# State-space scan of a decoder layer: eight state pairs of the second chunk are weighed straight behind their own scan

## The diff under test

In the second chunk each pair is weighed by VectorE right behind its own scan, ahead of the next scan, so the gate and the residual of the first chunk each stand behind one product less than they did among the same scans. The last pair is scanned in two halves by channel; GpSimd weighs the first half, VectorE the second. TensorE adds a pair of the second chunk up before it turns the drive three steps on. GpSimd's small work is put elsewhere: the second `u` at (0, 3) instead of (0, 4), the scaling of (0, 7) at (0, 2), that of (1, 1) behind the weighing at (0, 6), the carried states 4 at (0, 7), the `pick_q` constants behind the last pair. `pack_wo` goes to another bank and stands ahead of a drive.

```diff
-        POOL_WEIGHS = {(0, 1), (0, 4), (0, 6), (0, 7), (1, 0), (1, 1), (1, 2), (1, 3), (1, 4), (1, 5), (1, 6)}
+        POOL_WEIGHS = {(0, 1), (0, 4), (0, 6), (0, 7), (1, 0), (1, 1), (1, 2), (1, 3), (1, 4), (1, 5), (1, 6), (1, 7)}
+        WEIGHED_AT_ONCE = {(1, p) for p in range(0, PAIRS)}
...
# GpSimd
-            CARRY_AT = {(0, 5): (0, 2), (0, 6): (4,), (0, 7): (6,)}
-            SCALE_AT = {(0, p): ((0, p + SCALE_AHEAD),) for p in range(SCALE_AHEAD)} | {(0, 5): ((1, 0), (1, 1))}
+            CARRY_AT = {(0, 5): (0, 2), (0, 7): (4, 6)}
+            SCALE_AT = {(0, 0): ((0, 4),), (0, 1): ((0, 5),), (0, 2): ((0, 6), (0, 7)), (0, 5): ((1, 0),)}
             for s in order:
-                if back(*s):
+                if s in WEIGHED_AT_ONCE and s != order[-1]:
+                    pool.wait_ge(weighed.sem, weighed.at(s))
+                elif back(*s):
                     pool.wait_ge(weighed.sem, weighed.at(back(*s)))
...
                 if s == (0, 3):
                     second_dt()
-                if s == (0, 4):
                     second_u()
                 for of in SCALE_AT.get(s, ()):
                     scale_turned(*of)
-                if s in POOL_WEIGHS:
+                if s == order[-1]:
+                    weigh_last_half()
+                elif s in POOL_WEIGHS:
                     weigh_second(*s)
+                if s == (0, 6):
+                    scale_turned(1, 1)
...
                 if s == (1, 3):
-                    picks_q()
-                if s == (1, 5):
                     low_rows.by(pool.memset(k_stack[0:64, :, :].bitcast(FP32)[:, :, 0:CH // 2], 0.0), "k")
...
+            picks_q()
             first_key_rest()
             first_key_parts()
# VectorE
             for s in order[1:]:
-                if nxt(*s):
+                if nxt(*s) == order[-1]:
+                    scan_last(0)
+                    scan_last(1)
+                elif nxt(*s):
                     scan(*nxt(*s))
                 if nxt(*s, 2) and nxt(*s, 2)[0] == 1:
                     continue_state(nxt(*s, 2)[1])
-                weigh(*s)
+                if s not in WEIGHED_AT_ONCE:
+                    weigh(*s)
                 if s == (1, 0):
                     gate_y(0)
                 if s == (1, 3):
                     residual1(0)
+                if nxt(*s) in WEIGHED_AT_ONCE:
+                    weigh(*nxt(*s))
# TensorE
             for s in order:
-                if s == (1, 5):
-                    project_kv(0)
-                if nxt(*s, 3):
+                if s == (0, 2):
+                    pack_wo()
+                behind = s in WEIGHED_AT_ONCE and s != (1, 0)
+                if nxt(*s, 3) and not behind:
                     drive(*nxt(*s, 3))
                 if s == (0, 3):
                     turn_second()
-                if s == (0, 2):
-                    pack_wo()
-                if s == (1, 4):
-                    pe.wait_ge(packed.sem, packed.at("wo"))
-                sum_states(*s)
+                if s == order[-1]:
+                    sum_last()
+                else:
+                    sum_states(*s)
+                if nxt(*s, 3) and behind:
+                    drive(*nxt(*s, 3))
+                if s == (1, 5):
+                    project_kv(0)
```

More of the change, by code:

```diff
@@ L340, in decoder_kernel @@
         carry = sig("carry", range(0, PAIRS, 2))
-        scanned = sig("scanned", ["d0"] + order)
-        weighed = sig("weighed", order + ["last"])
+        scanned = sig("scanned", ["d0"] + order[:-1] + ["last_d0", order[-1]])
+        weighed = sig("weighed", order)
         pool_weighed = sig("pool_weighed", [s for s in order if s in POOL_WEIGHS])
@@ L511, in _ @@
                 stack(sp, "k2", 0, of_q, k2_stack[:, :, 0:SK])
-            sp.wait_ge(weighed.sem, weighed.at("last"))
+            states_read(sp, *order[-1])
             sp.dma_start(w1[:, C_RING - 1, :], w1_d[:, C_RING - 1, :]).then_inc(ffn_in, 16)
@@ L653, in weigh_second, with weigh_last_half @@
                                                    c_wide[:, k % C_RING, 1, :].unsqueeze(1).to_broadcast([P, DT, CH]), ALU.mult), (c, p))
+            def weigh_last_half():
+                k = order.index(order[-1])
+                c_landed(pool, *order[-1])
+                pool.wait_ge(scanned.sem, scanned.at("last_d0"))
+                place_free(pool, *order[-1])
+                flat = lambda ap: ap.rearrange("p n t -> p (n t)")
+                pool_weighed.by(pool.tensor_tensor(flat(wy[:, k % W_RING, 0, :, :]), flat(hs[:, PAIRS - 1, 0, :, :]), flat(c_wide[:, k % C_RING, :, :]), ALU.mult),
+                                order[-1])
             def second_dt():
@@ L676, in first_key_rest @@
             def first_key_rest():
-                pool.wait_ge(weighed.sem, weighed.at("last"))
+                pool.wait_ge(weighed.sem, weighed.at(order[-1]))
                 pool.wait_ge(k0_sb.sem, k0_sb.at("k0"))
@@ L943, in _ @@
                     both = mats[:, MAT_AT["wo1"].start:MAT_AT["wo2"].stop].rearrange("p (a w e) -> p a w e", a=2, e=D)[:, :, 0:2, :]
-                    packed.by(nc.scalar.copy(both, ps[:, 6, :].rearrange("p (a w e) -> p a w e", a=2, w=2)), "wo")
+                    packed.by(nc.scalar.copy(both, ps[:, 4, :].rearrange("p (a w e) -> p a w e", a=2, w=2)), "wo")
                 if s == (1, 4):
@@ L1208, in scan, with scan_last @@
                                                         driven, 0.0, ALU.mult, ALU.add), (c, p))
+            def scan_last(d):
+                c, p = order[-1]
+                if d == 0:
+                    dve.wait_ge(decay.sem, decay.at((c, p)))
+                    dve.wait_ge(continued.sem, continued.at(p))
+                flat = lambda ap: ap.rearrange("p n t -> p (n t)")
+                scanned.by(nc.vector.tensor_tensor_scan(flat(hs[:, p, d, :, :]), flat(dA[:, order.index((c, p)) % DA_RING, d, :, :]),
+                                                        ps[:, drive_bank(p) + d, :], 0.0, ALU.mult, ALU.add), (c, p) if d else "last_d0")
             def continue_state(p):
@@ L1221, in weigh @@
                 w, h, wide = wy[:, k % W_RING, :, :, :], hs[:, p, :, :, :], c_wide[:, k % C_RING, :, :]
[L1222 to L1225, removed]
+                if (c, p) == order[-1]:
+                    flat = lambda ap: ap.rearrange("p n t -> p (n t)")
+                    weighed.by(nc.vector.tensor_tensor(flat(w[:, 1, :, :]), flat(h[:, 1, :, :]), flat(wide), ALU.mult), (c, p))
+                elif (c, p) in POOL_WEIGHS:
+                    weighed.by(nc.vector.tensor_tensor(w[:, :, 0, :], h[:, :, 0, :], wide[:, 0, :].unsqueeze(1).to_broadcast([P, DT, CH]), ALU.mult), (c, p))
                 else:
@@ L1710, in sum_states @@
                         pe.wait_ge(pool_weighed.sem, pool_weighed.at((c, p)))
-                    if n and (c, p) == order[-1]:
-                        pe.wait_ge(weighed.sem, weighed.at("last"))
                     last = mm(two(ps[:, 5, :]), ident[:, :], wy[:, order.index((c, p)) % W_RING, :, n, :], start=(p == 0 and n == 0),
@@ L1715, in sum_states, with sum_last @@
                 pe_summed.by(last, (c, p))
+            def sum_last():
+                w = wy[:, order.index(order[-1]) % W_RING, :, :, :]
+                pe.wait_ge(pool_weighed.sem, pool_weighed.at(order[-1]))
+                for n in range(2):
+                    mm(ps[:, 5, chunk(0)], ident[:, :], w[:, 0, n, :], start=False, stop=False)
+                pe.wait_ge(weighed.sem, weighed.at(order[-1]))
+                for n in range(2):
+                    last = mm(ps[:, 5, chunk(1)], ident[:, :], w[:, 1, n, :], start=False, stop=(n == 1))
+                pe_summed.by(last, order[-1])
             def add_dp(c):
@@ L1723, in project_out @@
                     pe.wait_ge(gated.sem, gated.at(0))
+                    pe.wait_ge(mats_in, 16)
+                else:
                     pe.wait_ge(packed.sem, packed.at("wo"))
-                    pe.wait_ge(mats_in, 16)
                 for t in range(CT):
@@ L1748, in pack_wo @@
                 pe.wait_ge(mats_in, 16)
-                pe.wait_ge(xp_act.sem, xp_act.at((1, f"b{CT - 1}")))
+                pe.wait_ge(relu1.sem, relu1.at(DT - 1))
                 pe.wait_ge(consts.sem, consts.at("down"))
@@ L1752, in pack_wo @@
                     for w in range(H // UNIT):
-                        to = ps[:, 6, tile(2 * a + w)]
+                        to = ps[:, 4, tile(2 * a + w)]
                         mm(to, ident[:, :], wo_groups[a][:, 2 * w, :], start=True, stop=False)
```

## The program it belongs to

```python
dt = softplus(dt @ W_dt + b_dt)
def step(h, inp):                       # h: 256 channels x 16 states
    dA  = exp(dt_t[..., None] * A)
    h   = dA * h + dt_t[..., None] * B_t[:, None, :] * x_t[..., None]
    y_t = sum(h * C_t[:, None, :], axis=-1)
    return h, y_t
y = (ys + xc * Dp) * silu(z)            # the gate
x = x + y @ W_out                       # the residual, then self-attention on layernorm(x)
```

## Baseline

| | before |
|---|---|
| median of 3 runs | 177.75 us (176.83 to 177.91) |
| profiled execution: its own time | 177.92 us |
| its span, slowest core (all: 173.4 to 175.2) | 175.2 us |
| TensorE busy | 162.4 us (93%) |
| VectorE busy | 126.1 us (72%) |
| ScalarE busy | 115.6 us (66%) |
| GpSimd busy | 55.4 us (32%) |
| granted TensorE clock | 1.0 on seven cores, 0.999 on one |

### Its profile

How to read it: one execution, slowest core, us unless ns; L and a number is a source line. 1 busy time by engine, 2 the same in 40 slices (tenths; PEclk the granted TensorE clock), 3 DMA queues, 4 the chain that set the end, 5 groups by cost and what they waited for, 6 DMA issues and landing times.

```text
span 175.2 us, 4268 instructions; the slowest of 8 cores (173.4 to 175.2 us)
## 1 busy us (share of the span) xinstructions
PE 162.4 (93%) x1582; PEld 115.4 (66%) x1582; DVE 126.1 (72%) x281; ACT 115.6 (66%) x280; POOL 55.4 (32%) x97
## 2 busy tenths in 40 slices
PE   7899699889999999899978899999899999999994
PEld 2345366476655665345755476878677989979894
DVE  2597879999999999935669874986039962647362
ACT  2498899998999997204767675786765556215310
POOL 6198298277458477530680000000000000000000
PEclk9999999999999999999999999999999999999999
DMA  4860799832235322076650000000000000000000
GB/s 97 182 192 4 195 297 310 283 63 64 97 87 94 77 68 62 12 193 69 59 97 18 20 4 4 1 4 1 7 4 0 4 5 4 0 21 0 0 0 15
DMA packets 7784, 11.88 MB, mean 68 GB/s; under 512 B 2491, under 2 KB 5077, under 8 KB 7381
## 3 DMA queue, kind: packets, MB, share of 16 engines
q1 hardware_dynamic: 7085, 11.30, 26.9%
q10 hardware_dynamic: 680, 0.33, 0.8%
HBM read 10.46 MB, written 0.16 MB: 61 GB/s over the span
## 4 chain that ended last, share of the span: by engine, by line
PE 41%; ACT 5%; DMA 5%; issue 2%; DVE 2%; SPq 1%; POOL 1%; POOLq 0%; ACTq 0%
PE ps L1991 9%; PE ps L2006 9%; DMA k_stack<-parts_k 5%; PE ps L1912 4%; PE ps L1901 3%; PE ps L1888 3%; ACT hs L1003 2%; PE ps L1938 2%; SPq L437 1%; ACT k_stack L978 1%; PE ps L1876 1%; PE ps L1950 1%; PE ps L1963 1%; PE ps L1918 1%; PE ps L1966 1%
## 5 line engine op out<-in xcount | busy, mean ns | idle before, releaser
L1207 DVE TENSOR_TENSOR_SCAN hs<-dA,ps 128x1024 f32<-128x1024 f32 x15 | 34.1, 2277 | 0.1
L1713 PE MATMUL ps<-wy,ident 128*128 128x512 f32 x64 | 30.1, 596 | 0.1
L870 ACT ACTIVATE dA<-dts,a_neg 128x255 f32<-128x255 f32 x60 | 25.4, 495 | 0.0
L1343 DVE TENSOR_REDUCE nm<-ps 128x1 f32<-128x384 f32 (+1 forms) x32 | 17.9, 614 | 3.4 <-PE ps L1889 3.4
L1700 PEld LDWEIGHTS ps<-ident,hs 128*128 128x128 f32 x120 | 13.6, 141 | 8.6 <-issue 5.5
L854 ACT ACTIVATE hs<-uT,bt 128x256 f32<-128x256 f32 x42 | 18.2, 494 | 0.0
L1003 ACT ACTIVATE hs<-ps 128x768 f32<-128x768 f32 (+1 forms) x16 | 14.2, 915 | 5.8 <-PE ps L1904 5.8
L1700 PE MATMUL ps<-ident,hs 128*128 128x128 f32 x120 | 15.8, 274 | 2.1 <-ACT hs L854 1.6
L1713 PEld LDWEIGHTS ps<-wy,ident 128*128 128x128 f32 x64 | 11.1, 190 | 9.3 <-issue 7.7
L2006 PE MATMUL ps<-w,wy 128*128 128x128 f32 x128 | 16.0, 278 | 0.0
L652 POOL TENSOR_TENSOR wy<-hs,w 128x512 f32<-128x512 f32 x11 | 14.0, 1277 | 6.0 <-DVE wy L1224 5.5
(11 more groups left out here) (276 smaller groups left out, 322.3 us busy)
## 6 DMA issues: line engine op xcount, KB each, us to landing
w<-c_flat SPq DMA_DIRECT2D x16, 256.0 KB, 4.2
w<-in_w SPq DMA_DIRECT2D x1, 2048.0 KB
mats<-in_mats SPq DMA_DIRECT2D x1, 1028.0 KB, 7.7
w<-in_w SPq DMA_DIRECT2D x1, 1024.0 KB
w<-in_w SPq DMA_DIRECT2D x1, 768.0 KB
k_stack<-parts_k SPq DMA_DIRECT2D x6, 64.0 KB
k_stack<-parts_k SPq DMA_DIRECT2D x9, 38.5 KB
w_in<-in_w_in SPq DMA_DIRECT2D x2, 128.0 KB, 3.5
```

Of the source, the lines that this page charges most:

```text
L870: last = nc.scalar.activation(dA[:, order.index((c, p)) % DA_RING, d, n, 1:CH], dts[:, c, d, 1:CH], ACT.Exp, scale=a_neg[:, d, 2 * p + n:2 ...
L1207: scanned.by(nc.vector.tensor_tensor_scan(states, dA[:, k % DA_RING, :, :, :].rearrange("p d n t -> p (d n t)"), driven, 0.0, ALU.mult, AL ...
L1343: s_max.by(nc.vector.tensor_reduce(nm[:, i, h // GH, 0, h % GH:h % GH + 1], ps[:, MAX_BANK[i][h], 0:P * key_tiles(i)].unsqueeze(1), AX.X, ...
L1713: last = mm(two(ps[:, 5, :]), ident[:, :], wy[:, order.index((c, p)) % W_RING, :, n, :], start=(p == 0 and n == 0), stop=(p == PAIRS - 1 a ...
```

## Timing with the edit

The kernel now needs 1.3% less time.

| | before | after |
|---|---|---|
| median | 177.80 us (176.83 to 177.91, 4 runs) | 174.94 us (174.59 to 175.29, 4 runs) |
| profiled execution: its own time | 177.92 us | 175.29 us |
| spans of the eight cores | 173.4 to 175.2 us | 171.5 to 173.5 us |
| granted TensorE clock | 0.999 to 1.0 | 0.998 to 1.0 |

The ratio is 0.9865, with a 95% interval of 0.984 to 0.9889: 2.4 us less (0.0135 x 177.8), 2.0 to 2.8 us. The two medians lie 2.9 us apart.

The account below looks back on a forecast made before the run. VectorE was taken to bound the scan, and the key split with its transfers to end last behind it. The transfers landing 1.2 us sooner gave 177.75 - 1.2 = 176.55, predicted as 176.5 us, range 175.3 to 177.7.

Parts of the forecast that it names:

- VectorE bounds the scan.: Where the change acts, VectorE sets the scan's pace; two paths run behind it to the first maxima of self-attention.
- One scaling moves off GpSimd, which gives back 0.8 us, and all that follows shifts with it.: First chunk: a VectorE product slowed from 1.20 to 2.00 us regains 0.8 us, and all later VectorE work shifts.
- The contention itself: First chunk: two GpSimd scalings (42.47 to 44.51) overlap a VectorE product, which takes 2.00 us where undisturbed takes 1.20.
- VectorE ends 0.6 us sooner by the product given away, and the gate moves by 1.3 us or more.: Scan's end: GpSimd takes one of VectorE's three products, 0.62 us each; TensorE's sums no longer run far behind.
- The key transfers end last, and the queries' path stays hidden behind them.: Before self-attention's first maxima: key DMAs land last, 0.5 to 2 us sooner, 1.2 taken; queries' path gains about 2.
- The key split: GpSimd's splitting of the keys after the scan: about 0.5 us sooner with the 0.8 us, 0.3 later without it.

## Afterwards

### Why the time fell by 2.4 us, and what the prediction had right

**The main cause.** TensorE, level with VectorE through the scan, was relieved of the packing of the output weights in the one stretch where it had no gap; this alone moved the gate by 1.12 of 2.31 us. The rest came from smaller moves and the end of the scan. The second chunk's gate comes 2.31 us sooner after VectorE's first scan (53.58 us in place of 55.89), and self-attention behind it follows: the first maximum stands 10.66 to 10.76 us behind the gate in every kernel measured. The runs put the parts on top of each other:

| kernel | gate, us from the first scan | step | ratio of times |
|---|---|---|---|
| before | 55.89 | | 1 |
| + packing of the output weights moved into TensorE's gap | 54.77 | -1.12 | 0.9941 |
| + GpSimd's small work placed anew | 54.55 | -0.22 | 0.9933 |
| + each product behind its own scan, sums ahead of drives, pick constants behind the scan | 54.13 | -0.42 | 0.9913 |
| + last pair scanned in halves, one half weighed by GpSimd | 53.58 | -0.55 | 0.9865 |

So the largest single part is the least conspicuous: the packing, eight small matmuls that the kernel before did between a drive (TensorE's turning of the scaled inputs into PSUM) and a sum, 1.8 us on a TensorE that had no gap for the next 19 us. TensorE had idled 1.58 us just ahead of that drive, waiting for ScalarE.

The third step holds two things. The pick constants (`pick_q`), moved off GpSimd's queue beside a product of VectorE, gave 0.28 us: with the order of before, but constants and last pair as in the change, that product took 0.68 us in place of 0.96 and the last scan started 0.28 us sooner. The named feature, the order, is then left with some 0.14 us by itself (an estimate, 0.42 - 0.28; no run has it alone) and gave 0.75 us with the split last pair. The split gave 0.55 us under the new order and nothing under the old (last scan to gate 6.72 us with it, 6.66 without): only the two together let TensorE begin the last sums early.

The times agree with the gate only roughly. The median span of a core fell from 173.9 us to 172.1, 1.8 us, as 0.3 us is lost between the gate and VectorE's last instruction and 0.3 us behind that. The split's 0.55 us at the gate is 0.2 us in the median span, but 0.6 us in the median time. The time is that of the slowest core and falls by 2.4 us; where the difference comes from is not shown.

**"VectorE bounds the scan."** Half right. VectorE was busy nearly without a break, and so was TensorE from about 36 to 57 us. The two were level. A gain on VectorE alone was taken back by TensorE; relieving TensorE alone also helped VectorE, whose slowed product fell from 2.00 to 1.46 us.

**"One scaling moves off GpSimd, which gives back 0.8 us, and all that follows shifts with it."** This step failed. The product that it had met, of the sixth pair of the first chunk, did fall from 2.00 to 1.20 us. With GpSimd's small work of the first chunk placed anew and nothing else, though, the kernel took 177.54 us beside 177.29, and the second chunk opened at 25.95 us as before: the next scan waited 0.49 us for TensorE's drive, 0.24 us went before the first carried state, and the product that the moved second `u` now met grew from 1.20 to 1.53 us. In the sum for the whole change 0.8 us was nearly the right size for the first chunk (0.93 measured) for the wrong reason. The prediction never spoke of the packing, though it stood in the diff.

**The contention itself** was read rightly. The Trainium skill (SBUF — State Buffer, "Who interferes with whom") says that a VectorE instruction with two SBUF inputs contends with a GpSimd instruction that reads SBUF, that the shared pair of ports is an exclusive lock, and that the order of issue decides who blocks. The traces agree: before the change the product began at 43.59 us, GpSimd's scaling ended at 44.51, and the product took 2.00 us, 0.8 more than undisturbed. The scan of 128x1024, with one of its inputs in PSUM, took 2.27 to 2.29 us whether 1.0 or 2.3 us of it ran beside GpSimd's work; no scan ran without any. The other way round, a GpSimd product that began 0.16 us behind VectorE's took 1.65 us in place of 1.26 (with the order of before and the last pair split).

**"VectorE ends 0.6 us sooner by the product given away, and the gate moves by 1.3 us or more."** The direction and the first size hold: VectorE's last product ends 0.62 us sooner than with the split undone, and undoing it costs 0.55 us at the gate. The gate moved by 2.31, of which 1.34 came with the moves in the first chunk alone.

**"The key transfers end last, and the queries' path stays hidden behind them."** This step failed, and it set the size of the forecast. It came from the slowest core, which waited 0.96 us for the transfers; the other seven traces of the same execution name no such wait. With 768 KB of weights taken out of the transfers' way the time stayed (ratio 0.9995, 0.9974 to 1.0015), and so did the first maximum (66.56 us from the first scan, 66.55 before). What set the start of self-attention was the queries' path (gate, residual and projections), whose gain the prediction put at about 2 us and called hidden. Had it been counted, the forecast would have been 177.75 - 2 = 175.75. The key split did start 0.64 us sooner, near the forecast of 0.5, but by luck: it is 1.35 us sooner with the moves of the first chunk alone (0.8 forecast), and the rest of the change, which puts half of the last pair and the pick constants ahead of it, takes back 0.71 (0.3 forecast).

**The size.** Forecast were -1.2 us (176.5, range 175.3 to 177.7). Measured are -2.4 us by the ratio, which is 175.4 us and just inside the range; the median itself is 174.94 us, just under it. A gain of over 1%, which is what came, had a chance of 0.33.

### What to carry to other kernels

When two engines are both busy without a break through a stage, list what each one owes at the stage's end. A gain on one of them counts only up to the other's lateness: work that can go into an idle gap ahead of the stretch may be worth more than the work shortened inside it. Packing is such work here: moved ahead of one drive, 1.8 us of TensorE's time gave 1.12 us at the gate. Read the wait that ends a stage on all cores before you build a sum on it; the slowest core's own wait can be one that no other core has. Split the last item of a pipeline only when the engine behind it is idle by then: here the split gave 0.55 us or nothing, by the order of the sums.

### What the runs showed of the hardware

The time is that of the slowest of eight cores, and single cores lie 1 us or more above the others now and then, in most kernels here. In the profiled execution of the changed kernel two cores had spans of 173.3 and 173.5 us, the other six 171.5 to 172.4. On one of the two the last store, issued at 170.19 us, was followed by 3.3 us to the end of the span; on a core with 172.1 us it was issued at 169.87 and followed by 2.2 us. From VectorE's last instruction to the end of the span all eight cores took 1.9 to 2.0 us in the kernel before and with the split undone, but 2.2 us or more in the two kernels with the split last pair; why is open. The two cores' gates were level, 53.6 us from the first scan. A difference of a few tenths of a microsecond in the median therefore says less than the same event compared on every core, which agreed within 0.1 us for the gate in each kernel.
